# Shifted scores buffered by head, exponentials by head, regrouped first transfers and reordered low parts in a gated attention and expert kernel

## What was changed

ST2's two banks become one buffer a head: shifted scores of a pair's first head, its exponential and the second head's follow each other, and the next pair's copy stands between the two exponentials. The transfers are regrouped: all on one queue, with the token rows, two small constants and the gates in one, x and y of group 1 in one, of the groups 2 and 3 in one, and both turned inputs in one. The statistics of the rows are spread before the first scores, fillers are fewer, and GpSimd splits two weight parts rather than three before the residual.

```diff
-C_ID, C_SEL, C_L4, C_L8, C_OWN = 0, 128, 256, 272, 336
-FILL_SHIFT = (0, 2, 3, 2, 1, 0, 0, 0)
-SHIFT_IN_AV = (0, 1, 3)
+FILL_SHIFT = (0, 2, 4, 3, 1, 0, 0, 0)
+SHIFT_IN_AV = (0, 1)
...
         @block.sync
             sp.dma_start(x0[:, :], x0_dram).then_inc(x0_in, 16)
-            sp.dma_start(xtok[:, :], x).then_inc(x_in, 16)
+            sp.dma_start(early[:, :], early_dram).then_inc(x_in, 16)
+            sp.dma_start(y0[:, :], y0_dram).then_inc(y0_in, 16)
+            sp.dma_start(xy1[:, :, :], pair_dram).then_inc(xy1_in, 16)
             sp.dma_start(cst[:, :], consts).then_inc(const_in, 16)
-            sp.dma_start(xs[:, 0, :], xs_dram[:, 0, :]).then_inc(x1_in, 16)
-            sp.dma_start(ys[:, 1:, :], ys_dram[:, 1:, :]).then_inc(ys_in, 16)
-            sp.dma_start(xs[:, 1:, :], xs_dram[:, 1:, :]).then_inc(xs_in, 16)
-            sp.dma_start(gates[:, :], gates_in_dram.partition_broadcast(128)).then_inc(gates_in, 16)
-            sp.dma_start(vtok[:, :, :], yT).then_inc(v_in, 16)
-            sp.dma_start(xTsb[:, :, :], xT).then_inc(xT_in, 16)
+            sp.dma_start(xys[:, :, :, :], rows_dram).then_inc(xys_in, 16)
+            sp.dma_start(cols[:, :], cols_dram).then_inc(cols_in, 16)
...
         @block.gpsimd
+            pool.wait_ge(w_rstd, 1)
+            pool.tensor_scalar(wrm[:, 1:2], wrm[:, 0:1], wmv[:, 0:1], -1.0, ALU.mult, ALU.mult).then_inc(w_shift, 1)
...
+            pool.wait_ge(xy1_in, 16)
+            pool.wait_ge(kn_done, 2)
+            stacked_keys(1)
+            pool.wait_ge(const_in, 16)
             pool.tensor_scalar(wdiag[:, :], ident, wmv[:, 0:1], float(L), ALU.mult, ALU.mult).then_inc(w_diag, 1)
-            pool.wait_ge(y1_in, 16)
-            pool.wait_ge(kn_done, 2)
-            pool.wait_ge(qs_ready[0], 1)
-            stacked_keys(1)
             stacked_queries(1)
...
-            for n, (j, up) in enumerate(POOL_HIGH[:3]):
+            for n, (j, up) in enumerate(POOL_HIGH[:2]):
                 high_weights(j, up)
                 pool.wait_ge(wgu_high, n + 1)
                 low_weights(j, up)
-            residual(0)
-            high_weights(*POOL_HIGH[3])
-            residual(1)
-            residual(2)
-            pool.wait_ge(wgu_act_high, 1)
-            low_weights(2, 1)
+            for j, up in POOL_HIGH[2:]:
+                high_weights(j, up)
+            for k in range(3):
+                residual(k)
+            pool.wait_ge(wgu_high, 3)
+            low_weights(2, 0)
             pool.wait_ge(cT_high, 1)
             pool.tensor_tensor(cT_lo[:, :, :], cT[:, :, :], cT_hi[:, :, :].bitcast(F32), ALU.subtract).then_inc(cT_split, 1)
             pool.wait_ge(f_ve, 1)
             pool.tensor_tensor(frs[:, :], fve[:, :], mhalf[:, :], ALU.pow).then_inc(f_rstd, 1)
+            pool.wait_ge(wgu_act_high, 1)
+            low_weights(2, 1)
...
         @block.scalar
-            act.dma_start(y0[:, :], y0_dram).then_inc(y0_in, 16)
-            act.dma_start(ys[:, 0, :], ys_dram[:, 0, :]).then_inc(y1_in, 16)
...
-            def exponentials(p):
-                act.wait_ge(st_mm, p + 1)
-                act.activation(probs[:, 2 * p:2 * p + 2, :, :].rearrange("p h c t -> p (h c t)"), whole(ST2),
+            def exponentials(p, n):
+                act.wait_ge(st_mm, 2 * p + n + 1)
+                act.activation(probs[:, 2 * p + n, :, :].rearrange("p c t -> p (c t)"), ST2[:, n, :],
                                ACT.Exp).then_inc(exp_done, 1)
...
-            for p in range(2, PAIRS - 1):
+            for p in range(1, PAIRS - 1):
+                exponentials(p, 0)
                 shifted_queries(p + 1)
-                exponentials(p)
+                exponentials(p, 1)
...
         @block.tensor
-            def shifted_scores_may_start(p):
+            def first_shifted(p):
                 pe.wait_ge(m_done, p + 1)
                 if p:
-                    pe.wait_ge(exp_done, p)
+                    pe.wait_ge(exp_done, 2 * p - 1)
+                for c in range(TC):
+                    mm = score_less_maximum(p, c, 0)
+                mm.then_inc(st_mm, 1)
+            def second_shifted(p):
+                if p:
+                    pe.wait_ge(exp_done, 2 * p)
+                for c in range(TC):
+                    mm = score_less_maximum(p, c, 1)
+                mm.then_inc(st_mm, 1)
...
             pe.wait_ge(idle_set, 1)
-            busy(17)
-            pe.wait_ge(x0_bn, 1)
+            busy(13)
+            pe.wait_ge(x0_rstd, 1)
+            busy(2)
+            pe.wait_ge(q0_done, 1)
+            busy(2)
+            spread_statistics()
+            pe.wait_ge(qn0_done, 1)
+            busy(2)
+            scores(0)
+            scores(1)
             busy(4)
-            pe.wait_ge(x0_rstd, 1)
+            input_mean()
             busy(4)
-            pe.wait_ge(q0_done, 1)
-            busy(3)
-            pe.wait_ge(qn0_done, 1)
-            busy(3)
-            scores(0)
-            busy(3)
-            spread_statistics()
-            scores(1)
-            busy(6)
-            input_mean()
             shift_queries(0)
+            busy(1)
             shift_maxima(0)
-            busy(4)
-            shifted_scores(0)
             scores(2)
+            first_shifted(0)
+            second_shifted(0)
...
             shift_queries(4)
+            first_shifted(3)
             shift_maxima(4)
-            both_scores(3, 6)
+            second_shifted_and_scores(3, 6)
```

More of the change, by code:

```diff
@@ L33 @@
 VCOL = 32
-C_ID, C_SEL, C_L4, C_L8, C_OWN = 0, 128, 256, 272, 336
-C_ALL = 340
-FILL_SHIFT = (0, 2, 3, 2, 1, 0, 0, 0)
-SHIFT_IN_AV = (0, 1, 3)
+C_ID, C_L4, C_L8 = 0, 128, 144
+C_ALL = 208
+E_OWN, E_SEL, E_GATES = L, L + GROUPS, L + GROUPS + 128
+E_ALL = E_GATES + 2
+FILL_SHIFT = (0, 2, 4, 3, 1, 0, 0, 0)
+SHIFT_IN_AV = (0, 1)
 def expert_segments(j):
@@ L74, with flamingo_kernel @@
 NS = (FIRST[NB - 1]) // 128
-def flamingo_kernel(nc, x0_dram, y0_dram, xs_dram, ys_dram, x, xT, yT, gates_in_dram, wgu_dram, wd_dram, consts, out):
+def flamingo_kernel(nc, x0_dram, early_dram, y0_dram, pair_dram, consts, rows_dram, cols_dram, wgu_dram, wd_dram, out):
     with ExitStack() as ctx:
@@ L101, in flamingo_kernel @@
         sgq, sgk = x0[:, L:L + 1], y0[:, L:L + 1]
-        xs = sb("xs", [128, GROUPS - 1, L])
-        ys = sb("ys", [128, GROUPS - 1, L])
+        xy1 = sb("xy1", [128, 2, L])
+        xys = sb("xys", [128, 2, GROUPS - 2, L])
         x0st = sb("x0st", [128, 6])
@@ L116, in flamingo_kernel @@
         qn, qs, qm, kn, ks = (rounded[:, n, :, :] for n in range(5))
-        vtok = sb("vtok", [128, TC, W])
+        cols = sb("cols", [128, 2 * TC * W])
+        vtok, xTsb = (cols[:, n * TC * W:(n + 1) * TC * W].rearrange("p (c w) -> p c w", w=W) for n in range(2))
         vt = sb("vt", [128, TC, HEADS, VCOL])
@@ L131, in flamingo_kernel @@
         cT_lo = sb("cT_lo", [128, TC, W], F32R)
-        xtok = sb("xtok", [W, L])
+        early = sb("early", [W, E_ALL])
+        xtok, own_rows, select = early[:, 0:L], early[:, E_OWN:E_OWN + GROUPS], early[:, E_SEL:E_SEL + 128]
+        gates = early[:, E_GATES:E_GATES + 2]
         x1 = sb("x1", [W, L])
@@ L170, in flamingo_kernel @@
         MR = ps("MR", [128, 2, L])
-        x0_in, y0_in, x1_in, y1_in, xs_in, ys_in, x_in, const_in, v_in, gates_in, xT_in = (
-            sem(n) for n in ("x0_in", "y0_in", "x1_in", "y1_in", "xs_in", "ys_in", "x_in", "const_in", "v_in", "gates_in", "xT_in"))
+        x0_in, x_in, y0_in, xy1_in, const_in, xys_in, cols_in = (
+            sem(n) for n in ("x0_in", "x_in", "y0_in", "xy1_in", "const_in", "xys_in", "cols_in"))
         w_in = [sem(f"w_in{j}") for j in range(NB)]
@@ L213, in block_columns, with x_rows, y_rows @@
             return slice(weight_columns(j, 0), weight_columns(j, 1) + TC * BLOCKS[j])
+        def x_rows(g):
+            return xy1[:, 0, :] if g == 1 else xys[:, 0, g - 2, :]
+        def y_rows(g):
+            return xy1[:, 1, :] if g == 1 else xys[:, 1, g - 2, :]
         block = ctx.enter_context(nc.Block())
@@ L232, in flamingo_kernel @@
         means = (S[1][:, 1, 0:96], AV[:, 0, 0:32])
-        input_means = AV[:, 1, W:2 * W]
+        input_means = MR[:, 1, 0:W]
         row_statistics = AV[:, 1, 0:2 * GROUPS]
@@ L329, in _ @@
             stacked_queries(2)
-            pool.wait_ge(ys_in, 16)
             pool.wait_ge(kn_done, 3)
             stacked_keys(2)
-            pool.wait_ge(v_in, 16)
+            pool.wait_ge(cols_in, 16)
             pool.wait_ge(gates_done, 1)
@@ L411, in _ @@
             act.activation(qn[:, 1, :], q[:, 1, :], ACT.Copy, scale=sgq).then_inc(qn_done, 1)
+            act.wait_ge(const_in, 16)
+            act.activation(identr[:, :], ident, ACT.Copy).then_inc(identr_set, 1)
             def scaled_keys(g):
-                act.activation(kn[:, g, :], ys[:, g - 1, :], ACT.Copy, scale=sgk).then_inc(kn_done, 1)
+                act.activation(kn[:, g, :], y_rows(g), ACT.Copy, scale=sgk).then_inc(kn_done, 1)
```

(113 more changed lines are left out.)

34 lines of the change are left out of this document (11 added, 23 removed).

## The program it belongs to

```python
def layer(x, ctx, g_xattn, g_ffn, ...):           # x, ctx: (8, 128, 256), float32
    # attention over 16 heads of 8 channels; keys and values are both ctx, queries are layernorm(x)
    q = layernorm(x).reshape(8 * 16, 8, 256); k = v = ctx.reshape(8 * 16, 8, 256)
    s = 8 ** -0.25
    weight = softmax(einsum('bct,bcs->bts', q * s, k * s))
    x = x + tanh(g_xattn[0]) * einsum('bts,bcs->bct', weight, v).reshape(8, 128, 256)
    h = layernorm(x)
    # 8 experts of 176, the best 2 of the best 2 groups of 4, and a shared expert of 352
    wmat = group_limited_top2(softmax(h @ gate_weight.T))
    routed = sum_n wmat[:, n] * ((silu(h @ gate_w[n].T) * (h @ up_w[n].T)) @ down_w[n].T)
    shared = (silu(h @ sh_gate_w.T) * (h @ sh_up_w.T)) @ sh_down_w.T
    return x + tanh(g_ffn[0]) * (routed + shared)
```

## The kernel as it stood

| | |
|---|---|
| time, median of 3 (lowest, highest) | 51.79 us (51.69, 52.02) |
| profiled execution: its time, its span | 51.66 us, 49.7 us |
| PE, PEld busy | 44.6 us (90%), 35.4 us (71%) |
| POOL, DVE, ACT busy | 35.7 us, 31.3 us, 28.1 us |
| chain that ended last | PE 51%, POOL 32%, issue 5%, DVE 3%, ACT 3% |
| moved | 7.25 MB in 2596 packets |

### One profiled run, no edit

The page is one execution under the profiler, slowest core; times in us unless marked ns, Lnnn a source line. Parts: engine busy times, 40 slices in busy tenths (PEclk is TensorE's granted clock), DMA queues, the critical chain, the costliest instruction groups (busy, mean ns, idle before and its releaser), DMA issues.

```text
span 49.7 us, 979 instructions; the slowest of 8 cores (48.7 to 49.8 us)
## 1 busy us (share of the span) xinstructions
PE 44.6 (90%) x335; PEld 35.4 (71%) x335; DVE 31.3 (63%) x96; ACT 28.1 (56%) x52; POOL 35.7 (72%) x45
## 2 busy tenths in 40 slices
PE   0999999999999999999998989999999999999600
PEld 0999997888777555554623756688998999998200
DVE  2408842995999969991341685389989994730300
ACT  0654630796967887697584459399397634213000
POOL 5201468058998999999999999999999999900000
PEclk9999999999999999999999999999999999999999
DMA  0299698999999999997982000000000000000020
GB/s 0 26 298 275 156 182 255 362 309 298 327 308 366 325 337 349 338 300 219 288 288 105 0 7 0 0 0 0 0 0 0 0 7 0 0 0 0 0 86 20
DMA packets 2596, 7.25 MB, mean 146 GB/s; under 512 B 416, under 2 KB 1568, under 8 KB 2464
## 3 DMA queue, kind: packets, MB, share of 16 engines
q1 hardware_dynamic: 2304, 6.94, 46.6%
q10 hardware_dynamic: 288, 0.26, 1.6%
HBM read 7.07 MB, written 0.13 MB: 145 GB/s over the span
## 4 chain that ended last, share of the span: by engine, by line
PE 51%; POOL 32%; issue 5%; DVE 3%; ACT 3%; POOLq 0%; DVEq 0%; ACTq 0%
PE ST L687 14%; POOL wgu_lo L353 13%; POOL wgu_hi L349 7%; PE S L890 5%; PE S L898 4%; PE S L900 4%; PE S L899 4%; POOL rounded L318 3%; PE MR L934 3%; PE MR L929 3%; PE MR L928 3%; PE MR L930 3%; PE ST L914 3%; POOL q L308 2%; POOL rounded L304 2%
## 5 line engine op out<-in xcount | busy, mean ns | idle before, releaser
L353 POOL TENSOR_TENSOR wgu_lo<-wgu,wgu_hi 128x512 fp32r<-128x512 f32 (+2 forms) x8 | 13.4, 1694 | 0.2
L535 DVE TENSOR_REDUCE S<-S 128x4 f32<-128x1024 f32 x8 | 9.8, 1225 | 1.7 <-PE S L691 1.7
L687 PE MATMUL ST<-idle 128*128 128x256 f32 x44 | 8.9, 374 | 1.2 <-DVE idle L501 1.2
L687 PEld LDWEIGHTS ST<-idle 128*128 128x128 f32 x44 | 8.1, 279 | 1.4 <-DVE idle L501 1.2
L422 ACT ACTIVATE probs<-ST 128x1024 f32<-128x1024 f32 x7 | 7.2, 1025 | 1.5 <-PE ST L696 1.3
L366 POOL TENSOR_TENSOR rounded<-wd,wd_hi 128x512 fp32r<-128x512 f32 (+2 forms) x4 | 6.7, 1717 | 0.0
L696 PE MATMUL ST<-rounded 32*128 32x256 f32 x32 | 4.0, 325 | 0.3
L898 PE MATMUL S<-wgu_hi,cT_hi 128*128 128x256 f32 (+1 forms) x12 | 4.1, 343 | 0.0
L762 PE MATMUL AV<-probs,vt 128*32 128x256 f32 x48 | 3.8, 390 | 0.1
L691 PE MATMUL S<-rounded 32*128 32x256 f32 x32 | 3.9, 321 | 0.0
L318 POOL TENSOR_TENSOR rounded<-q,rounded 128x256 fp32r<-128x256 f32 x3 | 2.2, 731 | 2.3 <-ACT rounded L411 2.0
(11 more groups left out here) (147 smaller groups left out, 103.1 us busy)
## 6 DMA issues: line engine op xcount, KB each, us to landing
wd<-wd_dram SPq DMA_DIRECT2D x1, 1792.0 KB, 20.0
wgu<-wgu_dram SPq DMA_DIRECT2D x2, 512.0 KB, 13.9
wgu<-wgu_dram SPq DMA_DIRECT2D x1, 960.0 KB, 10.6
wgu<-wgu_dram SPq DMA_DIRECT2D x1, 832.0 KB, 12.3
wgu<-wgu_dram SPq DMA_DIRECT2D x1, 712.0 KB, 8.3
ys<-ys_dram SPq DMA_DIRECT2D x1, 256.0 KB, 5.5
xs<-xs_dram SPq DMA_DIRECT2D x1, 256.0 KB, 6.6
cst<-consts_dram SPq DMA_DIRECT2D x1, 170.0 KB, 4.6
```

What stands on the lines that cost most here:

```text
L353: pool.tensor_tensor(wgu_lo[:, dst], wgu[:, part_columns(j, up)], wgu_hi[:, dst].bitcast(F32), ALU.subtract).then_inc(wgu_split, 1)
L535: dve.tensor_reduce(maxima_of(p), S[p % 2][:, :, :].rearrange("p h (c s) -> p (h c) s", s=L), AX.X, ALU.max, negate=True).then_inc(s_max, 1)
L687: pe.matmul(ST2[:, 0, 0:256], idle[:, 0:128], idle[:, :], start=True, stop=True)
```

## Forecast, written ahead of the run

The prediction took attention's delivery to TensorE, then GpSimd, as bounds: attention about 1.6 us sooner, GpSimd allowing 1.8 us, discounted to 1.4 us for handoffs and later transfers. So 51.8 - 1.4 = 50.4 us, between 49.6 and 51.5.

## Measured

The edit cost 31.5% of the run time.

| | before | after |
|---|---|---|
| time, median of 4 executions (lowest, highest) | 51.91 us (51.69, 52.76) | 68.68 us (67.86, 69.01) |
| ratio after to before, 95% interval | | 1.315 (1.299 to 1.331) |
| profiled execution: its time, its span | 51.66 us, 49.7 us | 68.42 us, 66.1 us |
| spans of its eight cores | 48.7 to 49.8 us | 58.7 to 66.1 us |

What follows compares the result with a forecast made beforehand.

Steps and rivals of the forecast that it cites:

- Split by head, ScalarE was to need 1.5 us a pair, and seven pairs to give 1.2 us: In attention: two exponentials at about 1.09 us plus the copy take 1.5 us, saving 0.17 us a pair over seven pairs.
- the ring: Attention's loop through one buffer: exponential of both heads 1.02 us, the next 1.67 us after it, 0.24 us waiting for scores.
- The rival: Fewer fillers before the scores keep TensorE's matmuls at 0.215 us spacing, not about 0.11: 52.4 us; slower by over 1%, chance 0.10.
- GpSimd was then to bound the gain: GpSimd's low parts: 1.3 us earlier start plus 1.2 us margin, less about 0.7 us waiting for residuals, allows 1.8 us.
- The new start: Before attention: fewer fillers, statistics ahead of scores and early GpSimd keys bring first maxima about 0.4 us, GpSimd 1.3 us sooner.

## Review

### Why the prediction was wrong

Forecast was 50.4 us, faster with a chance of 0.77; measured were 68.68 us, slower by 31%. The main cause is TensorE's clock, lost by two parts of the change, each enough by itself. Shifted scores and exponentials by head let it fall inside attention: with all 31 fillers back ahead of the first scores, 55 of 64 cores still ended late and the kernel took 65.1 us, while with attention by pairs in that kernel 31 of 32 cores kept the clock and the time was 53.4 us. And the fewer fillers ahead of the first scores, 19 for 31, put alone into the kernel before, took it from 52.3 to 63.0 us, since many cores stayed at the low clock for part or all of attention. In the changed kernel a pair of heads takes 3.59 us at the low clock instead of 1.67, and the experts' matmuls, which begin when attention ends, began at 43.7 us instead of 29.4. Seven pairs at 1.92 us more are about 13.4 of these 14.3 us.

- **Split by head, ScalarE was to need 1.5 us a pair, and seven pairs to give 1.2 us.** This is the step that failed. It priced the ring by ScalarE and VectorE alone and never added up TensorE's time for a pair. By pairs, four matmuls on four different sets of 32 rows start within 0.01 us of each other, and eight of them hold TensorE for 0.44 us. By head, the two of a first head stand on the same rows and hold TensorE for 0.43 us alone. The pair grew by as much, from 1.67 to 2.11 us at the full clock, with ScalarE waiting 0.72 us for scores in it. At the full clock alone the order by head cost some 1.9 us (cores at 52.1 to 52.9 us for 49.9 to 51.2 with attention by pairs). At the low clock a pair takes 3.59 us by head and 2.57 by pairs. The Trainium skill, "TensorE: Matmul & The Clock Gate", Part 3 under "The mechanism", says that small matmuls overlap when each stands on its own group of rows; the trace agrees, with 0.01 us between the starts on different rows and 0.22 between two on the same ones.
- **The rival said that gaps in the start keep matmuls 0.215 us apart for most of attention, and gave 52.4 us.** The mechanism was named and is real; the price was wrong by 10 us even for the start alone. It took the loss as the gain eaten up and a little more. With the fewer fillers alone in the kernel before, the slowest core ran all of attention at the low clock, a pair every 2.57 us instead of 1.67, with TensorE busy without a break (2.00 of 2.00 us). In the changed kernel the clock of core 0 stayed at 0.50 until about 42 us.
- **That attention would itself lose the clock was not foreseen.** The prediction did not ask whether a loop in which TensorE is shown busy nearly all the time could lose it. With all the first fillers and the order by head, core 6 was shown busy in every microsecond from 16 us on, and at 25.6 us the clock fell all the same. Two cores fell at about 15 us, with 0.14 us idle in the microsecond before. With 27 more full-array fillers in attention and 4 ahead of the input mean, 39 cores of 40 held it. The Trainium skill, "TensorE: Matmul & The Clock Gate", "HAM oscillation — how this bites in real kernels", tells of a clock that falls while TensorE waits for data. The falls inside attention do not fit that, since there is no such wait ahead of them, and there the measurement decides.
- **GpSimd was then to bound the gain, with 0.7 us of waiting for the residuals.** The limit was right, the size was not. With attention by pairs and the full clock, GpSimd waited 2.8 us, because attention ended hardly sooner (gate matmuls at 28.9 to 29.6 us on three cores read, for 29.4 before), and TensorE waited 1.0 us for wd's low part. The old order of the low parts gave back 0.7 us (53.3 to 52.6). In the changed kernel, with attention 14 us longer, GpSimd waited 14.4 us for the first residual alone.
- **The new start was to give 0.4 us at the first maxima and 1.3 us for GpSimd.** GpSimd's start came: 9.4 to 10.3 us over the eight cores for 10.2 to 11.3. The first maxima did not: 7.5 to 9.5 us for 7.3 to 8.4. On the slowest core the spread of the statistics, now ahead of the scores, could start only at 6.60 us, when GpSimd had its input ready, and the scores followed at 7.72. With attention and low parts as before and every core at the full clock, transfers, statistics and early keys gave 52.4 to 52.9 us beside 52.3 to 52.7. So they gain nothing that can be measured, and they are not harmless: one or more cores lost the clock in four of eight executions (6 cores of 64), and those took 58.5 to 60.2 us. What in them does it was not tried apart.

Worked out from these runs: a core that keeps the clock has about 1.9 us from the order by head and 0.7 us from the low parts, some 2.6 us of the 16.8. The rest, about 14 us, came only with the low clock, though part of it is again the order by head, dearer there by 1.0 us a pair. How the two ways of losing the clock share it isn't separable, as they overlap: 65.1 us with one, 63.0 us with the other, 68.7 us with both. It stays open what in the matmuls by head lets the clock go, their few rows, their order or the few full-array ones among them. The runs show only that pairing them, or adding full-array ones, keeps it on nearly all cores.

### What to carry to other kernels

Before splitting a buffer so that one engine waits less, add up what the engine that fills it then does per turn: matmuls on 32 rows are cheap only while others on different rows run beside them. Treat fillers and the density of the early matmuls as part of the critical path, and after any change look at TensorE's clock on every core first, by the length of one kind of matmul as well as by the granted clock. The slowest of eight cores makes the time, so a loss of clock on few cores is enough: 6 late cores of 64 spoiled four of eight executions.

### What the runs showed of the hardware

- With all 31 first fillers and the order by head the clock fell at a different time on each core of one execution (about 15 to 26 us), on core 6 with TensorE shown busy in every microsecond from 16 us to the fall.
- The granted clock can be missing from a core's record. In the changed kernel a core with shifted scores of 489 ns mean had 1.00 in every window from 4 to 40 us, another with the same 489 ns had 0.50. The Trainium skill, "TensorE: Matmul & The Clock Gate", "Seeing it yourself", warns that such records can be unreliable; the traces agree.
- A third level of the granted clock, 0.81, shows in the experts' part of some cores: in the changed kernel core 4 had it from about 48 us to the end and needed 22.4 us from its gate matmuls on, core 0 had 1.00 there and needed 21.6.
- With attention by pairs and the new start, 7 of 96 core spans were late, and one of these falls was in a trace: at about 12 us, after 31 fillers and a pause of 1.04 us from about 8.3 us on. That the pause caused it is not shown.
- Of 24 executions of the kernel before, 22 took 51.7 to 52.8 us. One took 66.14 us with all cores at a mean clock of 0.64 to 0.79, and one 215 us.
